# Feed-forward quantiser: the block maxima of x and h in one buffer

## What was changed

One buffer `amax` holds the 16 block maxima of x and the 44 of h side by side, and `stride`, `inv` and `scale` are made from all 60 columns by one operation each, where there were two. In VectorE's body the stride follows both maxima, `bn_stats` stands between stride and reciprocal, `bn_aggr` between reciprocal and the products; the products and masks of x and h follow each other. On GpSimd the x scale between the two modulation steps goes, and the one scale stands where the h scale stood. Semaphores and their counts are adapted; `amax` is set to 1 once at the start, since the first and last turns fill only one of its parts.

```diff
@@ -1293,10 +1293,9 @@
         xn = sb("xn", [P, 2, D])
         xq = sb("xq", [P, 2, D])
         xtmp, htmp = sb("xtmp", [P, D]), sb("htmp", [P, FFN])
-        xamax, hamax = sb("xamax", [P, 2, D // BLOCK]), sb("hamax", [P, 2, FFN // BLOCK])
-        xstride, hstride = sb("xstride", [P, D // BLOCK]), sb("hstride", [P, FFN // BLOCK])
-        xscale, hscale = sb("xscale", [P, D // BLOCK]), sb("hscale", [P, FFN // BLOCK])
-        xinv, hinv = sb("xinv", [P, D // BLOCK]), sb("hinv", [P, FFN // BLOCK])
+        NX, NBLK = D // BLOCK, (D + FFN) // BLOCK
+        amax = sb("amax", [P, 2, NBLK])
+        stride, scale, inv = (sb(n, [P, NBLK]) for n in ("stride", "scale", "inv"))
         xqT = sb("xqT", [P, 2, DC, P])
         gate = sb("gate", [P, 2, FFN])
         h = sb("h", [P, FFN])
@@ -1317,11 +1316,11 @@
         s_gate, s_gu, s_silu, s_h, s_hq = sem("gate_done"), sem("gate_up_done"), sem("silu_done"), sem("h_done"), sem("hq_done")
         s_hT, s_hqT, s_out = sem("hT_done"), sem("hqT_done"), sem("out_done")
         s_gated, s_res = sem("gated"), sem("res_done")
-        s_xscale, s_hscale = sem("xscale_done"), sem("hscale_done")
+        s_scale, s_amax, s_stride, s_inv = (sem(n) for n in ("scale_done", "amax_set", "stride_done", "inv_done"))
         s_shift, s_magic = sem("shift_done"), sem("magic_set")
         s_xstep, s_hstep = sem("xstep_done"), sem("hstep_done")
         s_store = [sem(f"stored{i}") for i in range(2)]
-        QSTEPS, AT_MASK = 7, 5
+        QSTEPS, AT_MASK = 5, 3
         TIGHT = 1.0 + 2.0 ** -22
         xt = x_in.rearrange("(n p) d -> n p d", p=P)
         yt = x_out.rearrange("(n p) d -> n p d", p=P)
@@ -1401,19 +1400,17 @@
 
             def body(t, early, ahead, norm, turn, middle, hturn, last):
                 t4, t3, t2, t0 = t.plus(4), t.plus(3), t.plus(2), t.plus(-2)
-                if norm:
-                    ge(pool, s_xq, t2.n)
-                    pool.wait_ge(s_xchain, t2.n * QSTEPS + 1)
                 if ahead:
                     k, u = t3.n, t3.u
                     pool.wait_ge(s_centered, k + 1)
                     pool.tensor_tensor(xn[:, u, :], xn[:, u, :], mod_row(t3, 0), ALU.mult).then_inc(s_scaled, 1)
-                if norm:
-                    pool.tensor_scalar(xscale[:, :], xamax[:, t2.u, :], 1.0 / 6.0, 1e-12, ALU.mult, ALU.max).then_inc(s_xscale, 1)
                 if ahead:
                     k, u = t3.n, t3.u
                     pool.wait_ge(s_scaled, k + 1)
                     pool.tensor_tensor(xn[:, u, :], xn[:, u, :], mod_row(t3, 1), ALU.add).then_inc(s_xn, 1)
+                if norm:
+                    ge(pool, s_xq, t2.n)
+                    pool.wait_ge(s_xchain, t2.n * QSTEPS + 1)
                 if middle:
                     ge(pool, s_hq, t.n)
                     pool.wait_ge(s_hchain, t.n * QSTEPS + 1)
@@ -1422,8 +1419,8 @@
                     pool.wait_ge(s_gated, k + 1)
                     pool.wait_ge(s_xr[u], 16 * (t0.j + 1))
                     pool.tensor_tensor(res[:, u, :], res[:, u, :], xr[:, u, :], ALU.add).then_inc(s_res, 1)
-                if middle:
-                    pool.tensor_scalar(hscale[:, :], hamax[:, t.u, :], 1.0 / 6.0, 1e-12, ALU.mult, ALU.max).then_inc(s_hscale, 1)
+                if norm or middle:
+                    pool.tensor_scalar(scale[:, :], amax[:, t.u, :], 1.0 / 6.0, 1e-12, ALU.mult, ALU.max).then_inc(s_scale, 1)
                 if early:
                     k = t4.n
                     pool.wait_ge(s_mv, k + 1)
@@ -1436,20 +1433,22 @@
                     pool.tensor_tensor(shift[:, :], shift[:, :], rstd[:, 1:2], ALU.mult).then_inc(s_shift, 1)
                 if norm:
                     k, u = t2.n, t2.u
-                    pool.wait_ge(s_xscale, k + 1)
+                    pool.wait_ge(s_scale, t.n + 3)
                     pool.wait_ge(s_xchain, (k + 1) * QSTEPS)
-                    fp4_scale(pool, xq[:, u, :], xscale[:, :], P, D).then_inc(s_xq, 1)
+                    fp4_scale(pool, xq[:, u, :], scale[:, 0:NX], P, D).then_inc(s_xq, 1)
                 if middle:
                     k, u = t.n, t.u
-                    pool.wait_ge(s_hscale, k + 1)
+                    pool.wait_ge(s_scale, t.n + 3)
                     pool.wait_ge(s_hchain, (k + 1) * QSTEPS)
-                    fp4_scale(pool, hq[:, u, :], hscale[:, :], P, FFN).then_inc(s_hq, 1)
+                    fp4_scale(pool, hq[:, u, :], scale[:, NX:], P, FFN).then_inc(s_hq, 1)
             run(pool, body)
 
         @block.vector
         def _(dve):
             dve.wait_ge(s_mod, 16)
             v = nc.vector
+            v.memset(amax[:, :, :], 1.0).then_inc(s_amax, 1)
+            dve.wait_ge(s_amax, 1)
 
             def blocks(a):
                 return a.rearrange("p (n k) -> p n k", k=BLOCK)
@@ -1462,7 +1461,7 @@
                     xstep = Steps(dve, s_xchain, k * QSTEPS)
                     dve.wait_ge(s_xn, k + 1)
                     ge(dve, s_xq, k - 1)
-                    xstep.issued(v.tensor_reduce(xamax[:, u, :], blocks(xs), axis=AX.X, op=ALU.max, apply_absolute_value=True))
+                    xstep.issued(v.tensor_reduce(amax[:, u, 0:NX], blocks(xs), axis=AX.X, op=ALU.max, apply_absolute_value=True))
                 if middle:
                     k, u = t.n, t.u
                     hd = hq[:, u, :]
@@ -1472,45 +1471,42 @@
                     v.tensor_tensor(h[:, :].rearrange("p (a w) -> p a w", a=2),
                                     gate[:, u, :].rearrange("p (a w) -> p a w", a=2),
                                     gu_ps[:, 2:4, 0:HALF], ALU.mult).then_inc(s_h, 1)
-                if norm:
-                    xstep.wait()
-                    xstep.issued(v.tensor_scalar(xstride[:, :], xamax[:, t2.u, :], TIGHT / 6.0, TIGHT * 1e-12, ALU.mult, ALU.max))
                 if middle:
                     dve.wait_ge(s_h, t.n + 1)
                     ge(dve, s_hq, t.n - 1)
-                    hstep.issued(v.tensor_reduce(hamax[:, t.u, :], blocks(h[:, :]), axis=AX.X, op=ALU.max, apply_absolute_value=True))
+                    hstep.issued(v.tensor_reduce(amax[:, t.u, NX:], blocks(h[:, :]), axis=AX.X, op=ALU.max, apply_absolute_value=True))
                 if norm:
                     xstep.wait()
-                    xstep.issued(v.reciprocal(xinv[:, :], xstride[:, :]))
                 if middle:
                     hstep.wait()
-                    hstep.issued(v.tensor_scalar(hstride[:, :], hamax[:, t.u, :], TIGHT / 6.0, TIGHT * 1e-12, ALU.mult, ALU.max))
-                if norm:
-                    xstep.wait()
-                    ge(dve, s_xT, t2.n - 1)
-                    xstep.issued(v.tensor_tensor(blocks(xd), blocks(xs),
-                                                 xinv[:, :].unsqueeze(2).to_broadcast([P, D // BLOCK, BLOCK]), ALU.mult))
-                if norm:
-                    xstep.wait()
-                    xstep.issued(v.tensor_scalar(xtmp[:, :].bitcast(U32), xd.bitcast(U32), STEP_BITS, None, ALU.bitwise_and))
-                if middle:
-                    hstep.wait()
-                    hstep.issued(v.reciprocal(hinv[:, :], hstride[:, :]))
+                if norm or middle:
+                    v.tensor_scalar(stride[:, :], amax[:, t.u, :], TIGHT / 6.0, TIGHT * 1e-12, ALU.mult, ALU.max).then_inc(s_stride, 1)
                 if early:
                     k, u = t4.n, t4.u
                     dve.wait_ge(s_x[u], 16 * (t4.j + 1))
                     ge(dve, s_mv, t4.n)
                     v.bn_stats(stats[:, :], x[:, u, :]).then_inc(s_stats, 1)
-                if middle:
-                    hstep.wait()
-                    ge(dve, s_hT, t.n - 1)
-                    hstep.issued(v.tensor_tensor(blocks(hd), blocks(h[:, :]),
-                                                 hinv[:, :].unsqueeze(2).to_broadcast([P, FFN // BLOCK, BLOCK]), ALU.mult))
+                if norm or middle:
+                    dve.wait_ge(s_stride, t.n + 3)
+                    v.reciprocal(inv[:, :], stride[:, :]).then_inc(s_inv, 1)
                 if early:
                     dve.wait_ge(s_stats, t4.n + 1)
                     ge(dve, s_shift, t4.n)
                     v.memset(spare[:, :], 0.0)
                     v.bn_aggr(mean_var[:, :], stats[:, :]).then_inc(s_mv, 1)
+                if norm:
+                    dve.wait_ge(s_inv, t.n + 3)
+                    ge(dve, s_xT, t2.n - 1)
+                    xstep.issued(v.tensor_tensor(blocks(xd), blocks(xs),
+                                                 inv[:, 0:NX].unsqueeze(2).to_broadcast([P, NX, BLOCK]), ALU.mult))
+                if middle:
+                    dve.wait_ge(s_inv, t.n + 3)
+                    ge(dve, s_hT, t.n - 1)
+                    hstep.issued(v.tensor_tensor(blocks(hd), blocks(h[:, :]),
+                                                 inv[:, NX:].unsqueeze(2).to_broadcast([P, NBLK - NX, BLOCK]), ALU.mult))
+                if norm:
+                    xstep.wait()
```

(1 more changed line is left out.)

## The computation

```python
def fp4_quant_dequant(x):
    xb = x.reshape(shape[:-1] + (shape[-1] // BLOCK, BLOCK))
    scale = jnp.max(jnp.abs(xb), axis=-1, keepdims=True) / 6.0
    scale = jnp.maximum(scale, jnp.float32(1e-12))
    xn = xb / scale
    idx = jnp.searchsorted(_MID, jnp.abs(xn))
    q = _GRID[idx] * jnp.sign(xn) * scale
    return q.reshape(shape)
...
gate = fp4_linear(x, w_gate)          # fp4_linear quantises its input and its weight
y = fp4_linear(x, w_up)
h = jax.nn.silu(gate) * y
return fp4_linear(h, w_down)
```

## Baseline

| | |
|---|---|
| time, median of 3 | 9779.72 us (9773.81 to 9788.48) |
| profiled execution | 9794.44 us, span 9792.7 us |
| tiles in the two feed-forwards | 2 x 64 |
| block maxima of h in 9250 to 9650 us (second feed-forward) | 43, so about 9.3 us a tile (44 of other lines: 9.1) |
| ScalarE, second feed-forward, mean of one | x step (L1600) 508 ns, turned h (L1608, L1610) 683 and 257 ns, h step (L1614) 882 ns |
| GpSimd, second feed-forward, mean of one | x scale (L1412) 778 ns, h scale (L1426) 434 ns |

### One profiled run, no edit

One profiled execution on the slowest core, in us unless ns is written; L12 is line 12 of the kernel. 1 busy time (PEld: TensorE's weight loads), 2 busy tenths in 40 slices (PEclk: granted clock), 3 DMA queues, 4 the chain that ended last, 5 costly groups with the idle time before them and its releaser, 6 DMA issues. The chain is left out here.

```text
span 9792.7 us, 173946 instructions
## 1 busy us (share of the span) xinstructions
PE 8291.0 (85%) x48396; PEld 4749.3 (48%) x48396; DVE 8405.7 (86%) x13204; ACT 5593.9 (57%) x9153; POOL 4994.4 (51%) x4685
## 2 busy tenths in 40 slices
PE   4559999999999998499688888888688888888599
PEld 2236766766666666366333333333233333333366
DVE  4558888888888887699599999999599999999799
ACT  1237777777777776133366666665466565565233
POOL 0000000000000000188499999999599999999487
PEclk7779999999999999799899999999899999999799
DMA  5568898888888888311122211122122222212111
GB/s 180 195 221 280 281 283 281 279 283 279 280 282 281 280 282 253 102 43 42 66 77 79 79 71 62 68 77 79 54 84 88 88 88 88 83 71 73 45 42 40
DMA packets 1171859, 1447.34 MB, mean 148 GB/s; under 512 B 81354, under 2 KB 1051610, under 8 KB 1138688
## 3 DMA queue, kind: packets, MB, share of 16 engines
q1 hardware_dynamic: 1171520, 1444.17, 44.8%
HBM read 880.81 MB, written 564.60 MB: 148 GB/s over the span
## 5 line engine op out<-in xcount | busy, mean ns | idle before, releaser
L1960 POOL TENSOR_TENSOR mb_bx<-mb_dtu,mb_bc 128x512 f32<-128x512 f32 x2048 | 2661.3, 1323 | 8.6 <-DVE mb_hs L2060 8.2
L2203 PE MATMUL mb_y_ps<-mb_g,ident 128*128 128x512 f32 x4096 | 2188.1, 641 | 462.4 <-DVE mb_g L2020 238.4
L2247 ACT ACTIVATE mb_dA<-mb_dt,mb_a_neg 128x512 f32<-128x512 f32 x2048 | 1400.7, 688 | 1622.1 <-DVE mb_hs L2060 1073.1
L1396 POOL MEMSET f_magic<- 128x1 f32 x2 | 0.2, 98 | 3657.1 <-POOLq L127 3657.1
L2203 PEld LDWEIGHTS mb_y_ps<-mb_g,ident 128*128 128x128 f32 x4096 | 763.3, 199 | 1645.7 <-issue 726.3
L1007 ACT ACTIVATE at_tab<-at_e_ps 128x384 f32<-128x384 f32 x2064 | 1012.1, 490 | 814.8 <-PE at_e_ps L924 814.4
L1061 DVE TENSOR_REDUCE at_nmax<-at_s_ps 128x1 f32<-128x1024 f32 x1025 | 1255.3, 1225 | 35.1
L940 PE MATMUL at_pT_ps<-ident,at_probs 128*128 128x128 f32 x8192 | 1116.3, 279 | 102.5 <-ACT at_probs L1012 84.1
L1012 ACT ACTIVATE at_probs<-at_s_ps,at_nmax 128x1024 f32<-128x1024 f32 x1025 | 1140.8, 1113 | 62.5 <-DVE at_nmax L1061 39.3
L940 PEld LDWEIGHTS at_pT_ps<-ident,at_probs 128*128 128x128 f32 x8192 | 894.4, 141 | 406.4 <-ACT at_probs L1012 377.7
L2020 DVE TENSOR_TENSOR mb_g<-mb_hs,mb_bc 128x512 f32<-128x512 f32 x1472 | 995.1, 676 | 37.8 <-PE mb_y_ps L2203 36.6
(11 more groups left out here) (236 smaller groups left out, 14185.0 us busy)
## 6 DMA issues: line engine op xcount, KB each, us to landing
at_tables<-at_tab SPq DMA_DIRECT2D x1032, 384.0 KB, 4.0
at_skew<-at_tables SPq DMA_DIRECT2D x1030, 256.0 KB, 3.2
mb_bc<-mb_bc_rows SPq DMA_DIRECT2D x256, 1024.0 KB, 6.5
at_skew<-at_tables SPq DMA_DIRECT2D x773, 128.0 KB, 3.5
at_opnd<-at_q_st SPq DMA_DIRECT2D x130, 210.0 KB, 4.5
at_opnd<-at_kl_st SPq DMA_DIRECT2D x130, 210.0 KB, 4.7
at_opnd<-at_kr_st SPq DMA_DIRECT2D x130, 210.0 KB, 4.7
at_q_st<-st_parts SPq DMA_DIRECT2D x96, 256.0 KB
```

Of the source, the lines that this page charges most:

```text
L1960: pool.tensor_tensor(bx[:, s % RINGS, :], dtu[:, c, :], bc[:, 0, n, :], ALU.mult).then_inc(s_bx, 1)
L2203: nc.tensor.matmul(y_ps[:, c % 2, :], ident[:, :], g[:, s1 % RINGS, :], start=False, stop=(n == STATE - 1)).then_inc(s_y, 1)
L2247: nc.scalar.activation(dA[:, s % DA_RING, :], dt[:, c, :], ACT.Exp, scale=a_neg[:, c, n:n + 1]).then_inc(s_dA, 1)
```

## Timing with the edit

Change in run time: +0.65%.

| | time | ratio to the kernel before, 95% interval |
|---|---|---|
| before | 9780.13 us, median of 6 (9773.81 to 9788.48) | |
| after | 9845.48 us, median of 6 (9841.25 to 9847.87) | 1.0065 (1.0055 to 1.0075) |

The change made the kernel slower by 65 us. The two profiled executions differ by 48.1 us of span and not by 65 (9840.8 against 9792.7); that of before lies 14 us above its median. Between the first h (silu times up, before any rounding) of the first feed-forward and VectorE's first gated scan (g) of the mixer 730.3 us pass where it was 707.6, and between the last such g and the last h of the second feed-forward 728.5 where it was 702.0. So 49 us, all of the profiled difference, arise in the two feed-forwards, some 0.4 us in each of 128 turns.

A forecast was written before the change was run, and what follows sets the result against it. VectorE was taken to bound the feed-forward loop at some 9.2 us a turn, TensorE next at about 8.8. Of about 0.35 us saved, 0.3 over 128 turns, some 40 us, gave 9740 us, 9718 to 9775 8 times in 10.

The forecast's parts named there:

- The step that failed is the first: Feed-forward loop: VectorE sets the pace, some 9.2 us a turn without idle time, so what leaves it comes off every turn.
- the 0.37 us that was counted as saved: VectorE's x stride, 0.37 us from its start to the next operation's, leaves each feed-forward turn.
- The terms of the sum: VectorE, each turn: x stride 0.37 us and about 0.1 us of reciprocal saved, 0.12 us given back, leaving about 0.35 us.
- The reciprocal: VectorE's joint reciprocal over 60 columns: some 525 ns against 658 ns for the two, about 0.1 us saved.
- The stride: VectorE's joint stride over 60 columns: hardly more than the 485 ns of 44 columns.
- The penalty of 0.12 us: VectorE's stride directly behind the maximum of h: starts 0.04 us after its end, not 0.08 us ahead; 0.12 us given back.
- GpSimd's scale of x goes too: GpSimd, which has slack, loses its x scale of 0.78 us, so the scaled tiles come no later.
- TensorE as the next floor: TensorE idles only for the scaled h, 0.44 us a turn, so it can follow to about 8.8 us.
- The strongest rival: ScalarE's sequence delays the h addition, a net 0.2 us a turn lost, about 9805 us; slower by over 0.2%: 0.10.

## Looking back

### Why the prediction was wrong

The forecast was 9740 us, faster by 40; 9845 were measured, slower by 65.

The step that failed is the first: that VectorE sets the pace, that its groups show no idle time, and that what leaves it comes off every turn. VectorE is not held by its own work but by turns with GpSimd. The stride of x, over 16 columns, was recorded at 471 ns before and at 168 with nothing of VectorE changed, only GpSimd's scale of x moved; so most of the 0.37 us that was counted as saved was waiting for GpSimd. A busy VectorE without gaps was full of waits that its records contain. The Trainium skill's "SBUF — State Buffer", section "Who interferes with whom", has the rule that these two engines exclude each other in such instructions; the trace agrees, with these 471 and 168 ns.

The main cause of the loss: one turn of the feed-forward is a loop through VectorE and GpSimd, and the change made VectorE's part of it longer. GpSimd goes from the residual addition to the scaled h (5.8 us before, 5.9 after), VectorE's stride of h ends 0.04 to 0.05 us behind that, then come reciprocal, products and masks, then the gate (the down product times its modulation row), and the gate lets GpSimd begin its next residual addition. The operations that the change removed, stride and reciprocal of x, lay ahead of the stride's end, in VectorE's wait for GpSimd, where they cost nothing. Behind it stand now the reciprocal of all 60 columns (504 ns and not 421) and a mask of x and a product of x with its reciprocals that wait for GpSimd's modulation steps (787 and 555 ns, not 294 and 412), against a product of h with its reciprocals that waits less (906 and not 1099). From the stride's end to the gate it is 3.23 us where it was 2.77, on the mean of the inner 50 turns of each feed-forward: 0.46 us a turn. The gate had been just ahead of what held GpSimd before; now GpSimd waits about 1 us a turn for it. For 128 turns 0.46 us would be 59 us, an estimate; the two traces differ by 49 us in the feed-forwards, where the last turns lose nothing, and the medians by 65, since the profiled execution of before was 14 us above its median and that of after 3 below.

That the loop is the cause is shown by cutting it elsewhere: with VectorE as changed and GpSimd's four statistics operations moved ahead of the residual addition, out of the way from there to the scaled h, the kernel took 9791 us, as the kernel before did beside it (9791). The stride fell from 760 to 193 ns, while VectorE's part from the stride's end to the gate stayed at 3.27 us. Another cut missed: with VectorE's gate moved ahead of the products the kernel took 9876 us, as the product of h then met the residual addition (1413 ns) and the steps behind it came later; that run leaves the cause open. How the 0.46 us divides among the operations is read from the traces, not shown by a run of its own: with the x mask alone moved back ahead of the product of h the time stayed at 9847 us, since it still met a modulation step there.

The terms of the sum. The reciprocal was sized right, 504 ns against some 525 foreseen. The stride was not: 760 ns against hardly more than 485, and both were mostly waiting, as the joint stride took 193 ns once the statistics were moved. The penalty of 0.12 us for an operation right behind the one it reads was right for the stride behind the maximum of h (it starts 0.03 us after that one's end), but there were two such pairs, as the maximum of h also came to stand right behind h. Closing that gap alone, with the maximum of x put between the two, gave 9846 us, so it cost nothing in this loop.

The prediction said that GpSimd's scale of x goes too, so the scaled tiles come no later. That missed: GpSimd turned the freed time into a wait of about 1 us a turn for the gate, and TensorE's wait for the scaled h rose from 0.44 to 0.86 us a turn. TensorE as the next floor, at 8.8 us a turn, was never reached.

The strongest rival was ScalarE's x step, turned h and h step in one sequence. It named the right direction for the wrong reason. The wait appears (VectorE idles 5.0 us over 41 turns, 0.12 us each, before the addition that follows the h step), but with the x mask moved ahead of the product of h it went and the time stayed at 9847 us.

### What to carry to other kernels

Where VectorE and GpSimd work on SBUF side by side, take the smallest recorded time of an instruction of one shape as its cost (166 ns for the stride of x, 471 on the mean), treat the rest as a wait, and look at what GpSimd had running when it ended; an engine that looks full may be half of a loop. Find the loop first (which operation ends with which of the other engine), and ask of each removed operation whether it lay in the wait or behind it. When an order is changed, what falls beside what counts for more than one operation less: here moving four small operations of GpSimd was worth 0.65%, and with them moved, merging six operations into three brought nothing (9791 us against 9791).

### What the runs showed of the hardware

- The same tensor_scalar over 128x16 took from 166 to 517 ns over the 128 turns of the kernel before; a maximum over 128x256, which reads one operand, stayed between 405 and 421 ns with GpSimd at work beside it. The Trainium skill's "SBUF — State Buffer", "Who interferes with whom", says that a tensor_reduce never contends on this chip; the trace agrees.
- GpSimd waits as well: the second modulation step took 721 ns at the least and 1481 ns in the median of the changed kernel, where the h product started beside it.
- In the changed kernel the maximum of h, right behind the h that it reads, starts 0.03 to 0.04 us after that one's end in 72 of the 128 turns and 0.12 us after it in 56 (h ends at 9464.92, its maximum starts at 9465.04). An independent operation there, in the kernel before, starts 0.08 to 0.09 us ahead of that end in the inner turns.
